# A recommendation tower on eight cores: seven layer 2 weight loads held for nine gathers, twelve gathers behind the pause, one group's layer 1 packed into one tile, and the last tile summed by VectorE alone

## The chip, the cores and the metric

The kernel runs on one Trainium2 chip, on all 8 cores, each with 128 of the 1024 rows and its own copy of the weights and tables. Cores 0 to 3 are on one die, cores 4 to 7 on the other. The cores exchange nothing. A run's time is the device time of the slowest core, in microseconds (us). A change of under 2% is hardly told from no change for this kernel.

## The reference

Every row looks up 39 embeddings of 16 floats. They go through two interaction layers, whose outputs, with 16 dense inputs, go through three dense layers to one number a row.

```python
# M = 39 fields, D = 16, S = 128 maps
def _cin_layer(x0, xk, W, b):
    out = jnp.einsum('bhd,bmd,shm->bsd', xk, x0, W) + b[None, :, None]
    return jax.nn.relu(out)
x1 = _cin_layer(x0, x0, W1, b1)          # layer 1
x2 = _cin_layer(x0, x1, W2, b2)          # layer 2
p1 = x1.sum(axis=-1)
p2 = x2.sum(axis=-1)
z = jnp.concatenate([p1, p2], axis=-1)
...
h = jnp.concatenate([z, dense_ctx], axis=1)
h = jnp.maximum(h @ W_top1 + b_top1, 0.0)    # 272 -> 512
h = jnp.maximum(h @ W_top2 + b_top2, 0.0)    # 512 -> 256
y = h @ W_top3                               # 256 -> 1
```

## The kernel before

**Tiles and groups.** A tile is 8 rows times 16 embedding elements, 128 columns. There are 16 tiles (0 to 15) in six groups: group 0 is tiles 0 and 1, group 1 is tiles 2 and 3, group 2 tiles 4 to 6, group 3 tiles 7 to 9, group 4 tiles 10 to 12, group 5 tiles 13 to 15. Each group needs gathers (indirect DMAs that GpSimd issues, L361) of its embeddings: 6, 6, 8, 8, 8 and 8 of them, 44 in all, issued in that order.

**The way of a group** (1 to 5): when its last gather has landed, SyncE, which issues all other DMAs, writes the embeddings to HBM twice over (`circle`, L330), waits for that, and reads them back shifted (`pairs` and `near`, L340 and L341, six DMAs). GpSimd (VectorE for group 1) multiplies them in three pieces (`form_pairs`, L281). TensorE turns the embeddings (`turn_x0`, L406), and runs layer 1 as seven chunks (`layer1`, L436, two instructions each). ScalarE applies bias and relu and rounds (`first_maps`, L555 and L558), VectorE makes the low half (`maps_to_low`, L657). Only then may the group's first tile start layer 2. `turn_x0` waits for all six DMAs of its group.

**Layer 2** of a tile is ten blocks q of TensorE, three matmuls each (L460 to L462), into a ring of five PSUM banks. ScalarE scales seven of them by the embeddings (`scale`, L549), VectorE multiplies and adds the other three onto ScalarE's (`macs`, L614, L611 to L617). GpSimd adds some of ScalarE's seven results pairwise (`add_block`, L372), VectorE sums what is left in four quarters (`fold`, L631), during the next tile, ScalarE takes the relu (`relu_x2`, L565) and TensorE sums over the embedding elements (`sum_rows`, L468).

**What sets the order.** Each engine works through its own queue in order. GpSimd's is the list `POOL_WORK`, written out by hand: ("gather", n) issues the next n gathers, ("add", t, n) is one `add_block` of tile t, ("pairs", g, n) a piece of group g, ("hold",) waits for the first block of layer 2 of tile 0 (the pause). Where the chunks of layer 1 go is set by `PLANS`: a group is NEXT, DENSE or SPREAD. DENSE puts `turn_x0` and all seven chunks into the tile ahead of the group's first one, SPREAD puts `turn_x0` and six chunks two tiles ahead (the turn after block 0, chunk 0 after block 1) and the seventh chunk one tile ahead. Before, group 2 is DENSE and groups 3 to 5 are SPREAD.

**The start.** SyncE issues the first loads, then waits for the first six gathers (`gathered[0]`) and issues the eight layer 2 weight loads 2 to 9. VectorE puts group 0's embeddings apart, TensorE spreads them (`spread_x0`, L423, signals `spread`), ScalarE copies `near` (L577), VectorE forms the pairs of group 0, TensorE runs layer 1. ScalarE rounds weight blocks as they come (`w2_to_high`, L570), VectorE takes the rest (`w2_to_low`, L258).

**The end.** Tile 15's sum: TensorE adds three of its blocks through an identity matrix (`sum_last`, L506), VectorE adds two of them first (`pair_last`, L640) and reduces the bank (`fold_last`, L646). Then come `sum_rows`, the second half of the first dense layer (L523), the second dense layer (L528, its bias L526), and the last one.

## Time and profile before

| what | value |
|---|---|
| three runs, median (lowest to highest) | 200.15 us (199.77 to 202.34) |
| the profiled execution, its own time | 200.26 us |
| its span, from first to last instruction of the slowest core (core 1) | 198.4 us |
| spans of cores 0 to 7 | 183.8, 198.4, 189.3, 197.7, 183.9, 182.2, 184.8, 182.4 us |
| busy on core 1: TensorE, VectorE, ScalarE, GpSimd | 86%, 65%, 69%, 67% |

The profiled execution's time is 1.86 us more than the span of its slowest core. A row of the timeline gives the start and the duration in us, the engine, the line of the kernel, the operation, what it writes and reads with shapes, the count, and in brackets how long the engine had been idle and what released it. A duration of several instructions in one row includes their overlap. "remote" and "another core or an unknown queue" stand where the profile has no record of what released the engine.

### The profile page before, as it was taken

What the parts mean: (1) busy time and instruction counts of PE and PEld (TensorE: products, weight loads), DVE (VectorE), ACT (ScalarE), POOL (GpSimd) and SP (SyncE); (2) the same over time, 40 slices, a digit from 0 to 9 for tenths busy, and PEclk for the clock granted to TensorE, in tenths of its full rate; (3) what the DMA queues carried; (4) which work ended last, traced back from release to release, by engine and by line L of the source; (5) the groups of instructions that cost most, each with busy time, mean ns of one, the idle gap of its engine ahead of it and who ended that gap; (6) DMA issues with size and microseconds to landing.
All of it is one profiled execution on the core that took longest, in us unless ns stands there. A gap on an engine that the chain in (4) does not pass through costs nothing.

```text
span 198.4 us, 2588 instructions; the slowest of 8 cores (182.2 to 198.4 us)
## 1 busy us (share of the span) xinstructions
PE 170.5 (86%) x703; PEld 128.7 (65%) x703; DVE 129.9 (65%) x297; ACT 137.3 (69%) x477; POOL 132.9 (67%) x108
## 2 busy tenths in 40 slices
PE   0994579996009999999999999999999999999984
PEld 0783458774007866777776877776777768878661
DVE  0250818692082966799579977779965698898721
ACT  3114228962235956998779997799987799999520
POOL 4788007778859833988788898825998475768500
PEclk9999579999655999999999999999999999999999
DMA  4839353014925990000176000185000000000000
GB/s 98 227 96 244 102 118 70 8 8 101 175 48 104 195 238 24 0 2 6 26 140 144 5 0 5 26 175 109 0 0 0 0 0 5 2 0 0 0 0 0
DMA packets 11406, 12.41 MB, mean 63 GB/s; under 512 B 2699, under 2 KB 9851, under 8 KB 11392
## 3 DMA queue, kind: packets, MB, share of 16 engines
q1 hardware_dynamic: 9984, 11.92, 26.7%
q0 software_dynamic: 1408, 0.34, 2.1%
q8 instruction: 5, 0.08, 0.2%
q14 instruction: 9, 0.07, 0.2%
HBM read 11.67 MB, written 0.57 MB: 62 GB/s over the span
## 4 chain that ended last, share of the span: by engine, by line
PE 66%; ACT 10%; DVE 8%; another core or an unknown queue 7%; issue 4%; DMA 3%; SPq 1%; DVEq 0%; ACTq 0%
PE y_bank L460 17%; PE y_bank L462 15%; PE y_bank L461 15%; PE x_bank L436 12%; ACT scaled L549 7%; DMA w_parts<-in_w 3%; DVE scaled L614 2%; PE p_bank L468 2%; DVE x_sum L631 1%; PE y_bank L506 1%; DVE pairs L281 1%; ACT x_high L558 1%; ACT x_bank L555 1%; PE y_bank L528 1%
## 5 line engine op out<-in xcount | busy, mean ns | idle before, releaser
L549 ACT ACTIVATE scaled<-y_bank,x 128x128 f32<-128x128 f32 x432 | 122.7, 607 | 29.0 <-PE y_bank L462 22.7
L614 DVE SCALAR_TENSOR_TENSOR scaled<-y_bank,x,scaled 128x128 f32<-128x128 f32 x192 | 72.1, 446 | 37.5 <-PE y_bank L462 17.1
L460 PE MATMUL y_bank<-w_high,x_low 128*128 128x512 f32 (+1 forms) x160 | 73.7, 460 | 13.1 <-DVE x_low L657 13.1
L372 POOL TENSOR_TENSOR scaled<-scaled 128x512 f32<-128x512 f32 x46 | 59.5, 1295 | 24.2 <-DVE scaled L614 20.7
L462 PE MATMUL y_bank<-w_high,x_high 128*128 128x512 f32 (+1 forms) x160 | 63.2, 395 | 0.0
L461 PE MATMUL y_bank<-w_low,x_high 128*128 128x512 f32 (+1 forms) x160 | 63.2, 395 | 0.0
L361 POOL DMA_INDIRECT emb<-in_table,idx x44 | 47.1, 1070 | 22.1 <-PE y_bank L462 10.8
L460 PEld LDWEIGHTS y_bank<-w_high,x_low 128*128 128x128 f32 x160 | 30.7, 192 | 24.2 <-DVE x_low L657 14.0
L631 DVE TENSOR_REDUCE x_sum<-scaled 128x32 f32<-128x640 f32 (+4 forms) x60 | 40.5, 698 | 0.0
L461 PEld LDWEIGHTS y_bank<-w_low,x_high 128*128 128x128 f32 x160 | 30.9, 193 | 8.4
L462 PEld LDWEIGHTS y_bank<-w_high,x_high 128*128 128x128 f32 x160 | 30.7, 192 | 6.9
L436 PE MATMUL x_bank<-pairs,w_parts 117*128 117x384 f32 (+3 forms) x84 | 32.3, 491 | 2.9 <-DVE pairs L281 2.6
L281 POOL TENSOR_TENSOR pairs<-pairs,near 117x1152 f32<-117x1152 f32 (+1 forms) x12 | 25.2, 2126 | 4.8 <-DMA near<-circle 4.8
L436 PEld LDWEIGHTS x_bank<-pairs,w_parts 117*128 117x128 f32 (+1 forms) x84 | 17.6, 213 | 7.9 <-issue 4.2
L412 PE MATMUL y_bank<-sel 117*117 117x468 f32 x33 | 9.8, 463 | 5.3 <-ACT sel L573 5.3
L412 PEld LDWEIGHTS y_bank<-sel 117*117 117x117 f32 x33 | 7.5, 234 | 6.8 <-ACT sel L573 5.3
L565 ACT ACTIVATE x<-x_sum 128x128 f32<-128x128 f32 x16 | 7.0, 440 | 4.0 <-DVE x_sum L646 2.2
L570 ACT ACTIVATE w_high<-scaled 128x512 fp32r<-128x512 f32 (+1 forms) x10 | 6.1, 627 | 4.6 <-DMA scaled<-in_w 4.3
L555 ACT ACTIVATE x_bank<-x_bank,b_col 128x384 f32<-128x384 f32 (+1 forms) x6 | 3.4, 559 | 6.9 <-PE x_bank L436 6.9
L468 PEld LDWEIGHTS p_bank<-row_sum,x 128*128 128x128 f32 x32 | 5.2, 188 | 4.1 <-ACT x L565 3.3
L657 DVE TENSOR_TENSOR x_low<-x_bank,x_high 128x384 fp32r<-128x384 f32 (+1 forms) x6 | 3.0, 506 | 5.5 <-ACT x_high L558 5.5
L468 PE MATMUL p_bank<-row_sum,x 128*128 128x8 f32 x32 | 5.5, 244 | 1.2 <-ACT x L565 1.2
(56 smaller groups left out, 57.3 us busy)
## 6 DMA issues: line engine op xcount, KB each, us to landing
pairs<-circle SPq DMA_DIRECT2D x8, 409.5 KB
scaled<-in_w SPq DMA_DIRECT2D x9, 256.0 KB
pairs<-circle SPq DMA_DIRECT2D x4, 351.0 KB
wt<-in_W_top SPq DMA_DIRECT2D x2, 512.0 KB
w_parts<-in_w SPq DMA_DIRECT2D x1, 819.0 KB
emb<-in_table,idx POOLq DMA_INDIRECT x44
near<-circle SPq DMA_DIRECT2D x12, 58.5 KB
pairs<-circle SPq DMA_DIRECT2D x2, 273.0 KB
```

Of the source, the lines that this page charges most:

```text
L281: return engine.tensor_tensor(out, far, base, ALU.mult)
L361: pool.indirect_dma_start(emb[:, n * D:(n + 1) * D], None, a["table"], bass.IndirectOffsetOnAxis(ap=idx[:, n:n + 1].bitcast(U32), axis=0)) ...
L372: pool.tensor_tensor(here, here, there, ALU.add).then_inc(pool_added, 1)
L412: pe.matmul(y_bank[0:JM, RING - 1, 0:4 * JM], sel[:, 0, :], sel[:, 0:4, :].rearrange("p c n -> p (c n)"), start=True, stop=True)
L436: mm = pe.matmul(x1_bank[:, 0:used[g]], w1_sum[0:rows, c, :], pairs[0:rows, g % 2, c, 0:used[g]], start=(c == 0), stop=(c == CH - 1))
L460: pe.matmul(dst, low, w2_high[:, cols], start=True, stop=False)
L461: pe.matmul(dst, high, w2_low[:, cols], start=False, stop=False)
L462: mm = pe.matmul(dst, high, w2_high[:, cols], start=False, stop=True)
L468: pe.matmul(p2_bank[:, t * per_tile:(t + 1) * per_tile], x2[:, t % 2, :], row_sum[:, :], start=True, stop=True).then_inc(p2_summed, 1)
L549: ins = act.activation(field(t, n, k), y_bank[:, q % RING, k * S:(k + 1) * S], ACT.Copy, scale=x0[:, g % 2, u * M + m:u * M + m + 1])
L614: ins = dve.scalar_tensor_tensor(out=block, in0=y_bank[:, q % RING, k * S:(k + 1) * S], scalar=x0[:, g % 2, u * M + m:u * M + m + 1], in1= ...
L631: dve.tensor_reduce(x2_sum[:, t % 2, cols], slots(t)[:, cols, pool_adds(t):, :], AX_XY, ALU.add).then_inc(reduced, 1)
```

## The change

Five things are altered. SyncE issues weight load 2 at once, and loads 3 to 9 only when the first six gathers and three more (`half_gathered`, the first half of group 1's) have landed. GpSimd's list has twelve gathers behind the pause instead of sixteen, and the later entries stand in another order. Group 3 is DENSE. ScalarE rounds weight blocks 6 and 7 behind the first maps instead of only 7. Tile 15's sum is one VectorE instruction over the four blocks left by GpSimd, the three matmuls through the identity and `pair_last` go, the bias of the second dense layer moves ahead of the last `sum_rows`, and the relu of tile 13 and its `sum_rows` move to the end of tile 15.

```diff
-    POOL_WORK = [("gather", 12), ("bias",), ("hold",), ("gather", 16), ("add", 1, 1), ("add", 1, 2),
-                 ("pairs", 2, 0), ("pairs", 2, 1), ("pairs", 2, 2),
...
+    POOL_WORK = [("gather", 12), ("bias",), ("hold",), ("gather", 12), ("add", 1, 1), ("add", 1, 2),
+                 ("add", 2, 1), ("add", 2, 2), ("pairs", 2, 0), ("pairs", 2, 1), ("gather", 2), ("pairs", 2, 2), ("gather", 2),
...
         SMALL = 16 * 3
+        HALF = gathers[1] // 2
...
-        PLANS = {1: NEXT, 2: DENSE}
+        PLANS = {1: NEXT, 2: DENSE, 3: DENSE}
...
             sp.dma_start(bias[:, :], a["b2"]).then_inc(bias_in, 16)
+            w2_load(2)
             sp.wait_ge(gathered[0], 16 * gathers[0])
-            for q in range(2, NQ):
+            sp.wait_ge(half_gathered, 16 * HALF)
+            for q in range(3, NQ):
                 w2_load(q)
             for g in range(1, NGR):
                 n = gathers[g] * D
-                sp.wait_ge(gathered[g], 16 * gathers[g])
+                sp.wait_ge(gathered[g], 16 * (gathers[g] - (HALF if g == 1 else 0)))
...
-                                            ).then_inc(gathered[g], 16)
+                                            ).then_inc(half_gathered if 0 <= n - gather0[1] < HALF else gathered[g], 16)
...
-                    if q == SUM_AFTER and t >= 2:
+                    if q == SUM_AFTER and 2 <= t < NT - 1:
                         sum_rows(t - 2)
...
-            for c in range(3):
+            for c in range(H1 // P):
                 if c == 2:
                     pe.wait_ge(act_scaled, NA * NT - 2)
+                if c == 3:
+                    pe.wait_ge(act_scaled, NA * NT - 1)
                 top_x1(c)
-            for n in LAST_BLOCKS:
-                sum_last(n)
-            top_x1(3)
-            sum_rows(NT - 2)
-            sum_rows(NT - 1)
+            pe.wait_ge(dve_read, NV * NT)
+            pe.matmul(h2_bank, bt2_ones[:, H2:H2 + ROWS], bt2_ones[:, 0:H2], start=True, stop=False)
+            for t in range(NT - 3, NT):
+                sum_rows(t)
...
-            for q in range(2, 7):
+            for q in range(2, 6):
                 w2_to_high(q)
             act.wait_ge(small_in, SMALL)
             first_maps(0)
-            w2_to_high(7)
+            for q in range(6, 8):
+                w2_to_high(q)
...
-                    if t >= 2 and n == RELU_AFTER:
+                    if t >= 2 and n == (RELU_AFTER if t < NT - 1 else NA - 1):
                         relu_x2(t - 2)
...
             def fold_last():
-                dve.wait_ge(last_summed, 1)
+                t = NT - 1
+                dve.wait_ge(act_scaled, NA * NT)
+                dve.wait_ge(dve_read, NV * NT)
+                dve.wait_ge(pool_added, pool_steps(NT))
                 dve.wait_ge(folded, NT - 2)
-                dve.tensor_reduce(x2_sum[:, (NT - 1) % 2, :], last_bank.rearrange("p (s k) -> p s k", k=MB),
-                                  AX_X, ALU.add).then_inc(reduced, 1)
+                dve.tensor_reduce(x2_sum[:, t % 2, :], slots(t)[:, :, pool_adds(t):, :],
+                                  AX_XY, ALU.add).then_inc(reduced, 1)
```

GpSimd's queue from the pause on, before. "DMA emb" is a gather, "scaled" an addition, "pairs" a piece of a group, 117x1152 twice and 78x384 once for each group; the first pieces below are group 2's, the second group 3's, the third group 4's.

```order
L361 DMA emb<-in_table,idx 117x16 x16
L372 TENSOR_TENSOR scaled<-scaled 128x512 x2
L281 TENSOR_TENSOR pairs<-pairs,near 117x1152 x2
L281 TENSOR_TENSOR pairs<-pairs,near 78x384
L361 DMA emb<-in_table,idx 117x16 x4
L372 TENSOR_TENSOR scaled<-scaled 128x512 x4
L281 TENSOR_TENSOR pairs<-pairs,near 117x1152 x2
L281 TENSOR_TENSOR pairs<-pairs,near 78x384
L372 TENSOR_TENSOR scaled<-scaled 128x512 x2
L361 DMA emb<-in_table,idx 117x16 x4
L372 TENSOR_TENSOR scaled<-scaled 128x512 x3
L361 DMA emb<-in_table,idx 117x16 x4
```

Here group 4's eight gathers (the 29th to the 36th) are the four behind group 2's pieces and the four two rows behind group 3's, ahead of tile 5's three additions.

The same stretch of GpSimd's queue, after:

```order
L358 DMA emb<-in_table,idx 117x16 x12
L369 TENSOR_TENSOR scaled<-scaled 128x512 x4
L276 TENSOR_TENSOR pairs<-pairs,near 117x1152 x2
L358 DMA emb<-in_table,idx 117x16 x2
L276 TENSOR_TENSOR pairs<-pairs,near 78x384
L358 DMA emb<-in_table,idx 117x16 x2
L369 TENSOR_TENSOR scaled<-scaled 128x512 x4
L358 DMA emb<-in_table,idx 117x16 x4
L369 TENSOR_TENSOR scaled<-scaled 128x512 x2
L276 TENSOR_TENSOR pairs<-pairs,near 117x1152 x2
L276 TENSOR_TENSOR pairs<-pairs,near 78x384
L358 DMA emb<-in_table,idx 117x16 x4
```

Now tile 2's two additions stand ahead of group 2's pieces, group 3's gathers end between and behind these, and group 4's last four gathers stand behind tile 5's two additions and behind all of group 3's pieces.

TensorE's queue at the end, from the first dense layer to the second, before:

```order
L495 MATMUL y_bank<-p,wt 128x128
L506 MATMUL y_bank<-scaled,blocks_ident 128x512 x3
L494 MATMUL y_bank<-dense,wt_dense 128x128
L495 MATMUL y_bank<-p,wt 128x128
L468 MATMUL p_bank<-row_sum,x 128x8 x2
L523 MATMUL x_bank<-p,wt 128x128 x2
L523 MATMUL y_bank<-p,wt 128x128 x2
L528 MATMUL y_bank<-wt,h 128x256 x3
L526 MATMUL y_bank<-bt_ones 128x256
L528 MATMUL y_bank<-wt,h 128x256
```

And after:

```order
L492 MATMUL y_bank<-p,wt 128x128
L491 MATMUL y_bank<-dense,wt_dense 128x128
L492 MATMUL y_bank<-p,wt 128x128
L501 MATMUL y_bank<-bt_ones 128x256
L465 MATMUL p_bank<-row_sum,x 128x8 x3
L507 MATMUL x_bank<-p,wt 128x128 x2
L507 MATMUL y_bank<-p,wt 128x128 x2
L510 MATMUL y_bank<-wt,h 128x256 x4
```

The three products through the identity are gone from between the two halves, and the bias product has moved from between the last layers to ahead of the row sums.

## Rows read from the trace of the kernel before

**Rows 1.** Spans and mean granted TensorE clock, by core.

```profile
core 1: 198.4 us, clock 0.948
core 5: 182.2 us, clock 0.995
```

**Rows 2.** Chain of work that ended last, core 1: start, duration, what.

```profile
29.39 0.50 PE y_bank L460
...
45.78 9.00 another core or an unknown queue
...
59.14 0.79 PE y_bank L460
...
71.02 1.29 PE x_bank L436 x4
...
81.40 0.50 PE y_bank L460
...
90.62 0.65 PE x_bank L436 x2
...
117.73 0.65 PE x_bank L436 x2
...
186.93 2.59 PE y_bank L506 x6
189.55 0.70 DVE x_sum L646
...
193.90 0.62 PE y_bank L526 x2
```

**Rows 3.** The same chain of core 5.

```profile
22.12 0.50 PE y_bank L460
...
65.14 0.50 PE y_bank L460
```

**Rows 4.** Timeline of core 1, ScalarE.

```profile
17.64 0.38 ACT L577 ACTIVATE near<-y_bank 117x256 f32<-117x256 f32 x1 [6.77 <-remote]
...
54.89 1.01 ACT L549 ACTIVATE scaled<-y_bank,x 128x128 f32<-128x128 f32 x3 [1.73 <-remote]
```

**Rows 5.** Timeline of core 1, TensorE, the end of tile 1.

```profile
46.67 0.34 PE L462 MATMUL y_bank<-w_high,x_high 128*128 128x384 f32 x1
```

**Rows 6.** Timeline of core 5, ScalarE, the start.

```profile
14.78 0.39 ACT L577 ACTIVATE near<-y_bank 117x256 f32<-117x256 f32 x1 [3.34 <-PE y_bank L423]
...
18.37 1.29 ACT L570 ACTIVATE w_high<-scaled 128x512 fp32r<-128x512 f32 x2 [1.60 <-DMA scaled<-in_w]
...
20.74 0.45 ACT L555 ACTIVATE x_bank<-x_bank,b_col 128x256 f32<-128x256 f32 x1
```

**Rows 7.** Timeline of core 1, GpSimd.

```profile
13.96 1.19 POOL L361 DMA_INDIRECT emb<-in_table,idx  x1 [0.27 <-issue]
...
51.84 1.00 POOL L361 DMA_INDIRECT emb<-in_table,idx  x1 [0.27 <-issue]
...
93.64 0.99 POOL L361 DMA_INDIRECT emb<-in_table,idx  x1 [0.27 <-issue]
94.66 1.31 POOL L372 TENSOR_TENSOR scaled<-scaled 128x512 f32<-128x512 f32 x1
...
110.16 6.33 POOL L281 TENSOR_TENSOR pairs<-pairs,near 117x1152 f32<-117x1152 f32 x3 [0.63 <-DMA near<-circle]
...
184.97 1.28 POOL L372 TENSOR_TENSOR scaled<-scaled 128x512 f32<-128x512 f32 x1 [0.17 <-POOL scaled L372]
```

**Rows 8.** Timeline of core 1, SyncE's DMA issues.

```profile
12.28 3.84 SPq L308 DMA_DIRECT2D scaled<-in_w  x8
```

**Rows 9.** Timeline of core 5, VectorE.

```profile
47.18 1.49 DVE L614 SCALAR_TENSOR_TENSOR scaled<-y_bank,x,scaled 128x128 f32<-128x128 f32 x4
...
63.80 0.82 DVE L631 TENSOR_REDUCE x_sum<-scaled 128x32 f32<-128x640 f32 x1 [3.55 <-POOL scaled L372]
```

**Rows 10.** Timeline of core 5, TensorE, the start of tile 2.

```profile
42.30 0.50 PE L460 MATMUL y_bank<-w_high,x_low 128*128 128x512 f32 x1 [1.68 <-DVE x_low L657]
```

More of the change, by code:

```diff
@@ L79, in build @@
     assert NQ == 2 * RING and S == P and BANK % used[0] == 0
-    POOL_WORK = [("gather", 12), ("bias",), ("hold",), ("gather", 16), ("add", 1, 1), ("add", 1, 2),
-                 ("pairs", 2, 0), ("pairs", 2, 1), ("pairs", 2, 2),
-                 ("gather", 4), ("add", 2, 1), ("add", 2, 2), ("add", 3, 1), ("add", 3, 2),
-                 ("pairs", 3, 0), ("pairs", 3, 1), ("pairs", 3, 2),
-                 ("add", 4, 1), ("add", 4, 2), ("gather", 4),
-                 ("add", 5, 1), ("add", 5, 2), ("add", 5, 3), ("gather", 4),
-                 ("add", 6, 1), ("add", 6, 2), ("add", 6, 3),
-                 ("pairs", 4, 0), ("pairs", 4, 1), ("pairs", 4, 2),
-                 ("add", 7, 1), ("add", 7, 2), ("gather", 4),
+    POOL_WORK = [("gather", 12), ("bias",), ("hold",), ("gather", 12), ("add", 1, 1), ("add", 1, 2),
+                 ("add", 2, 1), ("add", 2, 2), ("pairs", 2, 0), ("pairs", 2, 1), ("gather", 2), ("pairs", 2, 2), ("gather", 2),
+                 ("add", 3, 1), ("add", 3, 2), ("add", 4, 1), ("add", 4, 2), ("gather", 4),
+                 ("add", 5, 1), ("add", 5, 2), ("pairs", 3, 0), ("pairs", 3, 1), ("pairs", 3, 2), ("gather", 4),
+                 ("add", 6, 1), ("add", 6, 2), ("add", 6, 3), ("gather", 4),
+                 ("add", 7, 1), ("add", 7, 2), ("pairs", 4, 0), ("pairs", 4, 1), ("pairs", 4, 2), ("gather", 4),
                  ("add", 8, 1), ("add", 8, 2), ("add", 8, 3),
@@ L183, in build @@
         gathered = [sem(f"gathered{g}") for g in range(NGR)]
+        half_gathered = sem("half_gathered")
         circle_out = [sem(f"circle_out{g}") for g in range(NGR)]
@@ L222, in build @@
         h1_by_dve = sem("h1_by_dve")
-        last_summed = sem("last_summed")
-        last_paired = sem("last_paired")
         y_step = sem("y_step")
@@ L239, in build @@
         h2_bank = y_bank[:, 3, 0:H2]
-        last_bank = y_bank[:, 0, :]
-        LAST_BLOCKS = [3, 6, 4]
         y_row_bank = y_bank[0:1, RING - 1, 0:ROWS]
@@ L524, in _ @@
             for k in range(H1 // P):
-                if k == H1 // P - 1:
-                    pe.matmul(h2_bank, bt2_ones[:, H2:H2 + ROWS], bt2_ones[:, 0:H2], start=False, stop=False)
                 pe.wait_ge(h1_by_dve if k % 2 else h1_by_act, k // 2 + 1)
-                mm = pe.matmul(h2_bank, h1[:, k, :], wt2[:, k, :], start=(k == 0), stop=(k == H1 // P - 1))
+                mm = pe.matmul(h2_bank, h1[:, k, :], wt2[:, k, :], start=False, stop=(k == H1 // P - 1))
             mm.then_inc(top_sum, 1)
@@ L632, in fold, with fold_last @@
                                   AX_XY, ALU.add).then_inc(reduced, 1)
-            def pair_last():
+            def fold_last():
                 t = NT - 1
-                here, there = scaled[:, t % BUFFERS, 4, :], scaled[:, t % BUFFERS, 5, :]
-                dve.wait_ge(act_scaled, NA * t + 6)
+                dve.wait_ge(act_scaled, NA * NT)
                 dve.wait_ge(dve_read, NV * NT)
-                dve.tensor_tensor(here, here, there, ALU.add).then_inc(last_paired, 1)
-            def fold_last():
-                dve.wait_ge(last_summed, 1)
+                dve.wait_ge(pool_added, pool_steps(NT))
                 dve.wait_ge(folded, NT - 2)
-                dve.tensor_reduce(x2_sum[:, (NT - 1) % 2, :], last_bank.rearrange("p (s k) -> p s k", k=MB),
-                                  AX_X, ALU.add).then_inc(reduced, 1)
+                dve.tensor_reduce(x2_sum[:, t % 2, :], slots(t)[:, :, pool_adds(t):, :],
+                                  AX_XY, ALU.add).then_inc(reduced, 1)
             def copy_x0(g):
@@ L700, in _ @@
                         macs(t, *n)
-                    if what == "behind" and t == NT - 1 and n[0] == 2:
-                        pair_last()
                     if what == "behind" and t == 0 and n[0] == 0:
```

12 lines of the change are left out of this document (removed).

## The prediction

> **What bounds the kernel now.** I read the spans of the cores first. Core 1 sets the time with 198.4 us, core 5 does the same work in 182.2 [rows 1]. So the first question is where the 16.2 us lie, and the chain of waits of both cores answers it. Layer 2 of tile 0 starts at 29.39 on core 1 and at 22.12 on core 5; tile 2 at 59.14 and at 42.30; tile 4 at 81.40 and at 65.14 [rows 2, 3, 10]. After tile 4 both need 117.0 us (198.4 less 81.4, 182.2 less 65.1). The whole difference is made ahead of tile 4: 7.3 us before tile 0, 9.6 more in tiles 0 and 1, and 0.6 given back in tiles 2 and 3.
>
> The timelines show what is missing there. ScalarE's copy of `near`, which waits only for the first bank that TensorE spreads, starts at 14.78 on core 5 and at 17.64 on core 1 [rows 4, 6]. TensorE's last matmul of tile 1 starts at 46.67 on core 1 and takes 0.34 us, but ScalarE takes up that block only at 54.89, "remote" [rows 4, 5]. So TensorE had done the work and its signal reached the others some 8 us late; the chain puts 9.00 us of it down to an unknown queue [rows 2]. Both stretches end shortly after a run of gathers: the last one in the second stretch starts at 51.84 [rows 7]. In the first the eight weight loads are issued from 12.28 on, beside gathers 7 to 12 [rows 7, 8]; in the second group 2's `pairs` transfers run beside gathers 9 to 16 of the sixteen. From tile 4 on TensorE bounds: from group 3's first chunk at 90.62 to group 4's at 117.73 lie 27.1 us [rows 2] with 30 blocks of layer 2 and 7 chunks of 0.65, so a block costs 0.75 us all told, and a tile without chunks 7.5.
>
> **Part 1, the weight loads.** The three gathers more are gathers 7 to 9. The ninth starts at 13.96 [rows 7]. The sixth started 4.4 us earlier and had landed by 12.28, when the loads were issued [rows 8], about 2.7 us after its start; so loads 3 to 9 are now issued from 16.7 on. The spreading, over by about 16 on core 5, then has no loads beside it. On core 1 that removes the late start of `near` and of layer 1. But the loads come later, and ScalarE must round blocks 3, 4 and 5 ahead of group 0's maps. On core 5 the third load, issued 0.9 us behind the first, was taken up at 18.37 after a wait for the DMA, 6 us after 12.4 [rows 6]. Block 5 is now the third: 22.7, plus 0.6 for rounding. The maps stood at 20.74 and tile 0 1.4 behind them [rows 3, 6], so tile 0 starts at 24.6: 2.5 us later than core 5 before, 4.8 earlier than core 1 before. Bounds on core 1: 22.1 if the loads land faster, 29.4 if the signals stay late. I take 24.6, since only the loads' own landing is certain to be in the way. Issue of load 2 alone costs SyncE half a microsecond that waits for nothing, and loads 6 and 7, rounded behind the maps, are wanted by blocks 6 and 7 of tile 0, over 4 us later: nothing. Behind the waiting SyncE stand group 1's transfers, whose gathers land later anyway.
>
> **Part 2, twelve gathers.** A gather takes 1.27 us of GpSimd (1.00 and 0.27 idle, rows 7). The pause opens 1.3 us after tile 0 starts, at 25.9, and twelve gathers end at 41.1. Group 2's eighth gather is where it was in the queue. What goes is four gathers beside group 2's transfers: 5.1 us of overlap. I expect most of the second stretch of late signals to go with it. With core 5's pace (42.30 less 22.12) tile 2 starts at 44.8. GpSimd now adds for tile 2 ahead of group 2's pieces: the second addition needs VectorE's second block of tile 2, done at 48.7 on core 5 [rows 9], now 51.2, so it ends at 52.5, and the first piece (6.33 for three [rows 7], 2.7 for the first by its size) at 55.2. From group 2's first chunk to tile 4 lie 10.4 us on core 1 (71.02 to 81.40, rows 2): tile 4 at 65.6. In return VectorE's wait of 3.55 us for GpSimd's additions ahead of tile 4 [rows 9] is gone. For signals still late in part I add a quarter of the 9.0 us: 67.8 on the slowest core, against 81.40: **-13.6**. Bounds: 65.6, and 81.4.
>
> **Part 3, GpSimd's queue behind tile 4, with group 3 dense.** TensorE's work is only moved: chunks of tiles 5 and 6 all go to tile 6. What counts is who comes late. I work it out at core 1's old positions. TensorE reached group 3's first chunk at 90.62; a tile later, without chunks, it is 98.1. GpSimd ended four gathers at 94.6 and began tile 5's first addition at 94.66 [rows 7]; the second follows and ends at 97.4, and then come group 3's pieces, the first ready at 100.1, all at 103.7. TensorE waits 2.0 us. From there to the turn of group 4 in tile 8 lie 7 chunks and 19 blocks, 18.8 us, and 0.4 us of wait for the maps, since dense ones end close to the next tile: 119.3. Group 4's last four gathers now stand behind group 3's pieces: the fourth starts at 103.7 and 4 us, 107.7. Before, it started at 93.64 and the group's transfers had landed at 110.16, when GpSimd stopped waiting for them [rows 7]: 16.5 us later. So they land at 124.2 now, 4.9 us after TensorE wants them, where before it had several us to spare. Group 4's first piece is ready another 2.7 later: its first chunk at 126.9 instead of 117.73, **+9.1**. Bounds: +2.4 (only the first wait and the maps) and +9.1; I take +8.7, as a lightly loaded queue could land it half a microsecond earlier. Group 5's gathers are issued behind group 4's pieces as before in kind, and TensorE is now as late as they are: nothing.
>
> **Part 4, the end.** GpSimd's last addition ends at 186.25 [rows 7], VectorE's reduction of the bank at 190.24, after six instructions through the identity [rows 2]. Now VectorE reduces 16 numbers for each of 128 maps in one instruction, 2048 elements. 640 take 0.82 us [rows 9], 512 take 0.70 [rows 2], about 1 ns an element: 2.25. It starts at 186.5, behind three quarters of tile 14's sum, and ends at 188.75: 1.5 us. The bias product of 0.62 [rows 2] stood between the second layer's halves with its operands long there; it now hides behind VectorE's sum. Together **-2.1**. The relu and row sum of tile 13, moved behind the last blocks, fit in the same 2.25 us. Bounds: -0.9 (if the row sums queue behind the bias) and -2.5.
>
> **Sum.** -13.6 + 8.7 - 2.1 = -7.0. The profiled execution took 200.26 us (span 198.4 and 1.86 around it), 0.1 above the median of the runs: 193.3 us.
>
> A page speaks against part 1 and part 2. By the row, ScalarE took up a finished block at 54.89, 8 us late, while transfers were heavy. The Trainium skill, SBUF — State Buffer, section "SBUF: two separate sides", says that engine ports and DMA ports are disjoint, so that neither slows the other. By that rule the late signals are not the transfers' doing, holding loads frees nothing, and the time is that of the second rival below, 206.9; by the reading of the rows it is 193.3. Core 5 has the same transfers and no late signal, which bears the page out for a core of its die; that only core 1 is late beside them, and just then, speaks for the other.
>
> **Rivals.**
> First, the signals are late in the second stretch as before: group 2's own transfers are still there, and the first two thirds of the gathers too. Then tile 0 to tile 4 take 52.0 us as before: -4.8 + 8.7 - 2.1 = +1.8, 202.1 us. For it: the chain shows the 9.00 us begin at 45.78, about when SyncE turns to group 2. Against: the wait ends with the last gather, and that is 5 us earlier now. Chance 0.22.
> Second, slower: the signals are late with any run of gathers, loads or not. Then tile 0 starts at 29.4 again, nothing comes back ahead of tile 4, and group 4's late transfers in tile 8 are paid in full: +8.7 - 2.1 = +6.6, 206.9 us. It decides from the point at which the start gives back less than 2.6 us. For it: both stretches end within about 2 us of the last gather. Against: the first six gathers have no such wait. Chance 0.14.
> Third, group 4's transfers are not late, because they land faster without others beside them or TensorE is slower to arrive: the price of part 3 is 2.0, and the time 200.26 - 13.6 + 2.0 - 2.1 = 186.6. Against: the 16.5 us are from a stretch with little else in the queue. Chance 0.12.
>
> **How the numbers follow.** My forecast has 0.52, with 189.5 to 196.5 of its own (full recovery of the start, or 5 us of it lost). Forecast and third rival are faster by over 2%, but for a rest of 0.02: 0.62. The first rival is within 2% of 200.15, about what a measurement can tell from no change, and so is the rest: 0.24. The second is slower: 0.14. The range reaches from the third rival to the first, 186.5 to 202.5; it leaves out the second.
>
> **What the changed profile would show.** Weight loads issued near 16.7; `near` at about 14.8 on core 1 too; tile 0 near 24.6; TensorE's blocks of tile 1 taken up within a microsecond; tile 4 near 68; TensorE idle for 2 us ahead of group 3's first chunk and for about 5 us in tile 8 ahead of the turn, released by `near`'s transfer; the last reduction with 2048 elements in 2.25 us. I am wrong if the late signals come back in other places, beside the gathers that now stand between group 2's pieces and behind group 3's, where layer 1 hands over to the maps; or if tile 8 shows no wait.

## The result, and the profile after

| | median us | lowest to highest | runs |
|---|---|---|---|
| before | 199.96 | 199.28 to 202.34 | 4 |
| after | 210.13 | 207.82 to 210.91 | 4 |

The change makes the kernel slower: ratio 1.05, 95% interval 1.036 to 1.064. Forecast were 193.3 us, with a range of 186.5 to 202.5. The profiled execution took 210.91 us (before: 200.26). In some executions, of the kernel before too, two or four cores are granted only some 0.8 of the clock over the whole span (two or four cores in each of the four behind the 210.13 us, cores 6 and 7 in the profiled one; and four of the six behind g's median below), which says nothing of the change, so I read cores 1 and 5, as before.

Spans and mean granted clock of the kernel after, to hold against [rows 1]:

```profile
core 1: 207.7 us, clock 0.918
core 5: 196.3 us, clock 0.939
core 7: 209.1 us, clock 0.815
```

Core 1 lost 9.3 us and core 5 lost 14.1. Where, shows TensorE's timeline of core 1 at the first matmul of tiles 0, 2, 4 and 9 (start, duration, instruction, idle time before it and what ended it):

```profile
29.19 0.50 PE L457 MATMUL y_bank<-w_high,x_low 128*128 128x512 f32 x1 [1.48 <-DVE x_low L635]
...
53.88 0.80 PE L457 MATMUL y_bank<-w_high,x_low 128*128 128x512 f32 x1 [5.15 <-DVE x_low L635]
...
76.70 0.50 PE L457 MATMUL y_bank<-w_high,x_low 128*128 128x512 f32 x1 [0.31 <-DVE x_low L635]
...
135.99 0.48 PE L457 MATMUL y_bank<-w_high,x_low 128*128 128x512 f32 x1
```

In the kernel before, tile 9 starts here:

```profile
127.05 0.48 PE L460 MATMUL y_bank<-w_high,x_low 128*128 128x512 f32 x1
```

With 29.39, 59.14 and 81.40 from [rows 2], three stretches come out. The start to tile 4 is 4.7 us shorter on core 1 (forecast 13.6 on the slowest core). Tiles 4 to 8 take 59.3 us in place of 45.6: 13.7 longer (forecast 8.7). From tile 9 to the end it is 71.7 in place of 71.4: 0.3 longer (forecast 2.1 shorter). -4.7 + 13.7 + 0.3 = +9.3. On core 5 tile 4 starts at 65.46; the forecast for a core without late signals was 65.6, and before it was 65.14.

**The start.** ScalarE's copy of `near` on core 1, to hold against the first of [rows 4], and SyncE's seven weight loads there, against [rows 8]:

```profile
19.38 0.38 ACT L559 ACTIVATE near<-y_bank 117x256 f32<-117x256 f32 x1 [7.35 <-remote]
```

```profile
16.32 3.17 SPq L303 DMA_DIRECT2D scaled<-in_w  x7
```

The loads are held as planned, from 12.28 to 16.32. But `near` is not earlier for it: 19.38 where it was 17.64. ScalarE had been waiting since 12.0; on core 5 the same signal came at 14.73, before the first held load goes out at 16.32. So on core 1 it was late already while no held load was on its way, and tile 0 stays at 29.2.

**Tiles 4 to 8.** The chain of waits of core 1, as far as it concerns groups 3 and 4:

```profile
91.43 1.29 POOL scaled L369
...
101.60 1.00 POOL emb L358
102.86 2.47 DMA emb<-in_table,idx
106.20 3.82 DMA circle<-emb
112.32 8.85 DMA near<-circle
121.24 2.64 POOL pairs L276
124.01 1.62 PE x_bank L433 x2
```

GpSimd ends tile 5's second addition at 92.7, which is where I had put it (97.4, less the 4.7 that everything is earlier). The last of group 4's four late gathers starts at 102.86 (forecast 107.7 less 4.7, 103.0). Group 4's transfers have landed at 121.2, 18.4 us after that start, where before it was 16.5 [rows 7]. The 1.9 us more lie in the write of the embeddings: the reads back go out 7.2 us after the last gather starts, in place of 5.1. Not every core has it; in the same execution the landing takes 16.1 us on core 3 and 15.7 on core 0.

TensorE on core 1, at group 3's first chunk, at the turn of group 4 in tile 8, and at its first chunk:

```profile
95.47 0.98 PE L433 MATMUL x_bank<-pairs,w_parts 117*128 117x384 f32 x1 [2.49 <-POOL pairs L276]
...
121.21 0.54 PE L403 MATMUL x_bank<-ident,near 39*128 39x39 f32 x3 [5.63 <-DMA near<-circle]
...
122.70 0.63 PE L459 MATMUL y_bank<-w_high,x_high 128*128 128x512 f32 x1
124.01 1.62 PE L433 MATMUL x_bank<-pairs,w_parts 117*128 117x384 f32 x2 [0.68 <-POOL pairs L276]
```

Both waits that were forecast are there: 2.49 for 2.0, and 5.63 for 4.9. What was not forecast stands in the durations: a layer 2 matmul takes 0.63 us where it takes 0.39 to 0.40 elsewhere, and the chain counts one chunk (two instructions) with 1.62 where it had 0.65 [rows 2]. The same stretch by windows (length, TensorE's busy time with its instructions, granted clock, DMA share, GB/s):

```profile
115.40:121.20 5.80, 0.18 (x1) 0.81 0.62 126
121.20:129.20 8.00, 7.31 (x17) 0.50 0.00 0
129.20:136.00 6.80, 6.80 (x30) 1.00 0.13 15
```

Behind the wait TensorE works at 0.50 of its clock (1.2 of 2.4 GHz) for 8 us and does 17 instructions there, against 30 in the 6.8 us that follow.

**The end.** The chain of core 1, to hold against the last lines of [rows 2]:

```profile
195.29 2.30 DVE x_sum L624
...
197.97 0.61 PE p_bank L465 x2
...
198.93 1.22 PE x_bank L507 x4
...
201.01 3.43 PE y_bank L510 x8
```

VectorE's single reduction takes 2.30 us; 2.25 were forecast. But TensorE's clock is at a half from 197.5 on, and the eight instructions of the second dense layer take 3.43 us, where before they took 1.99 (1.35 and 0.64, on either side of the bias); there the clock stood at 1.00 from 184 to 194. The windows of core 1 after:

```profile
194.00:197.50 3.50, 3.50 (x18) 1.00 0.00 0
197.50:204.30 6.80, 6.00 (x19) 0.50 0.00 0
```

### The profile page after: what moved, and what is told of

The parts are those of the page before. It is cut to its first block, busy times and chain, and to the rows that moved or that the text cites. A ratio compares the mean times of both kernels' runs of the same rounds, so it can differ in the third digit from the quotient of the medians.

```text
span 209.1 us, 2573 instructions; the slowest of 8 cores (196.3 to 209.1 us)
## 1 busy us (share of the span) xinstructions
PE 186.7 (89%) x697; PEld 145.6 (70%) x697; DVE 133.0 (64%) x296; ACT 142.0 (68%) x477; POOL 132.1 (63%) x107
## 4 chain that ended last, share of the span: by engine, by line
PE 59%; POOL 14%; DMA 12%; DVE 6%; issue 4%; ACT 3%; SPq 2%; DVEq 0%; POOLq 0%
PE y_bank L457 16%; PE y_bank L458 15%; PE y_bank L459 15%; PE x_bank L433 9%; POOL emb L358 6%; POOL pairs L276 5%; DMA near<-circle 5%; DVE scaled L597 3%; DMA scaled<-in_w 2%; DMA emb<-in_table,idx 2%; POOL scaled L369 2%; DMA circle<-emb 2%; PE y_bank L510 2%; ACT scaled L531 2%; DVE x_sum L614 1%
## 5 line engine op out<-in xcount | busy, mean ns | idle before, releaser
L531 ACT ACTIVATE scaled<-y_bank,x 128x128 f32<-128x128 f32 x432 | 126.9, 511 | 38.0 <-PE y_bank L459 36.7
L457 PE MATMUL y_bank<-w_high,x_low 128*128 128x512 f32 (+1 forms) x160 | 80.9, 506 | 5.4 <-DVE x_low L635 5.4
L458 PE MATMUL y_bank<-w_low,x_high 128*128 128x512 f32 (+1 forms) x160 | 69.3, 433 | 0.0
L459 PE MATMUL y_bank<-w_high,x_high 128*128 128x512 f32 (+1 forms) x160 | 69.2, 432 | 0.0
L358 POOL DMA_INDIRECT emb<-in_table,idx x44 | 47.3, 1075 | 17.2 <-issue 10.5
L457 PEld LDWEIGHTS y_bank<-w_high,x_low 128*128 128x128 f32 x160 | 35.4, 221 | 16.2 <-DVE x_low L635 6.3
L458 PEld LDWEIGHTS y_bank<-w_low,x_high 128*128 128x128 f32 x160 | 35.6, 222 | 9.6 <-issue 4.2
L459 PEld LDWEIGHTS y_bank<-w_high,x_high 128*128 128x128 f32 x160 | 35.5, 222 | 6.8
L433 PE MATMUL x_bank<-pairs,w_parts 117*128 117x384 f32 (+3 forms) x84 | 35.0, 525 | 2.0 <-POOL pairs L276 1.9
L433 PEld LDWEIGHTS x_bank<-pairs,w_parts 117*128 117x128 f32 (+1 forms) x84 | 17.9, 218 | 7.4 <-issue 4.6
L253 DVE TENSOR_TENSOR w_low<-scaled,w_high 128x512 fp32r<-128x512 f32 (+1 forms) x10 | 6.6, 691 | 2.0 <-ACT w_high L552 2.0
L403 PE MATMUL x_bank<-ident,near 39*128 39x39 f32 x16 | 2.4, 259 | 5.4 <-DMA near<-circle 5.4
```

The source lines that it names most:

```text
L253: return engine.tensor_tensor(w2_low[:, cols], w2_raw(q), w2_high[:, cols].bitcast(F32), ALU.subtract)
L358: pool.indirect_dma_start(emb[:, n * D:(n + 1) * D], None, a["table"], bass.IndirectOffsetOnAxis(ap=idx[:, n:n + 1].bitcast(U32), axis=0)) ...
L433: mm = pe.matmul(x1_bank[:, 0:used[g]], w1_sum[0:rows, c, :], pairs[0:rows, g % 2, c, 0:used[g]], start=(c == 0), stop=(c == CH - 1))
L457: pe.matmul(dst, low, w2_high[:, cols], start=True, stop=False)
L458: pe.matmul(dst, high, w2_low[:, cols], start=False, stop=False)
L459: mm = pe.matmul(dst, high, w2_high[:, cols], start=False, stop=True)
```

## The experiments

Twelve kernels were run. In the table "late core" is the slowest core of the die whose signals are late in that execution (cores 0 to 3 on some chips, 4 to 7 on others), and the times are those of its trace. The kernel before had a median of 199.4 to 200.2 us in each set of runs. The sets ran on different chips, so differences of under 2 us between them are better read from the columns of the traces.

| kernel | late core | tile 4 starts | tiles 4 to 8 | last block to end | median us |
|---|---|---|---|---|---|
| before | 1 | 81.4 | 45.6 | 15.0 | 199.96 |
| after | 1 | 76.7 | 59.3 | 15.3 | 210.13 |
| a held loads alone | 5 | 79.8 | 45.6 | 15.0 | 199.66 |
| b queue and dense group 3 alone | 7 | 75.1 | 59.0 | 14.9 | 207.96 |
| c new end alone | 7 | 80.7 | 45.6 | 15.0 | 199.64 |
| d after, group 4's gathers early | 7 | 77.3 | 53.2 | 15.1 | 203.61 |
| e four gathers behind group 2's pieces | 1 | 78.3 | 51.4 | 14.9 | 205.06 |
| f four gathers ahead of group 2's pieces | 3 | 75.0 | 45.6 | 15.0 | 193.98 |
| g gathers 7 to 12 behind the spreading | 3 | 76.6 | 45.6 | 15.0 | 206.41 (195.42 profiled) |
| h after, TensorE busy in the waits | 1 | 76.1 | 56.3 | 15.0 | 206.38 |
| i both splits, f and g | 3 | 75.3 | 45.6 | 14.9 | 194.07 |
| k dense group 3 alone | 3 | 80.3 | 45.1 | 14.9 | 199.40 |
| m f, new end, wide work ahead of the wait | 0 | 74.3 | 45.6 | 17.9 (13.8 on core 3) | 196.78 |
| p d and h together | 5 | 75.4 | 51.4 | 16.2 | 201.30 |

### The three parts, one by one: a, b, c

**a**, the held loads alone (with the lines that these need, and the rounding of blocks 6 and 7, as the diff of the change has them):

```diff
+w2_load(2)
 sp.wait_ge(gathered[0], 16 * gathers[0])
-for q in range(2, NQ):
+sp.wait_ge(half_gathered, 16 * HALF)
+for q in range(3, NQ):
...
```

> The kernel before with part 1 alone: weight loads 3 to 9 wait for nine gathers, load 2 goes early, blocks 6 and 7 are rounded behind the maps. Theory G (the late signals of the first stretch go with the gathers, whatever the loads do): tile 0 starts at 29 on core 1 as in both kernels, the second stretch keeps its late signals because sixteen gathers stand in one run, tile 4 starts near 81, and the time is 199 to 201 us, ratio 1.00. Theory L, that of the prediction (the loads beside the gathers make the signals late): tile 0 of core 1 starts at 24.6 and the time is about 195 us.

Measured: 199.66 us (198.66 to 200.79, 6 runs) beside 199.49. On core 7 of its trace the seven loads go out at 16.70, and tile 0 starts at 29.40:

```profile
16.70 3.16 SPq L310 DMA_DIRECT2D scaled<-in_w  x7
```

```profile
29.40 0.51 PE L464 MATMUL y_bank<-w_high,x_low 128*128 128x512 f32 x1 [1.48 <-DVE x_low L662]
```

On the slow cores part 1 does nothing. That falsifies the reading on which 4.8 us of the forecast stood. On the other die it costs something that the slower cores hide: tile 0 starts there at 23.6 to 26.3, and at 22.2 to 23.1 in c, which ran on the same chip with the loads as before.

The late signal need not be the one for `near`. Here `near` starts between 15.1 and 16.2 on the four cores of the late die; what is late is VectorE's start on the pairs of group 0, which waits for the last bank of the spreading, on core 7:

```profile
20.77 1.82 DVE L283 TENSOR_TENSOR pairs<-y_bank,near 117x768 f32<-117x768 f32 x2 [5.77 <-remote]
```

**b**, GpSimd's new list and group 3 in tile 6, alone:

```diff
-POOL_WORK = [("gather", 12), ("bias",), ("hold",), ("gather", 16), ("add", 1, 1), ("add", 1, 2),
+POOL_WORK = [("gather", 12), ("bias",), ("hold",), ("gather", 12), ("add", 1, 1), ("add", 1, 2),
+             ("add", 2, 1), ("add", 2, 2), ("pairs", 2, 0), ("pairs", 2, 1), ("gather", 2), ("pairs", 2, 2), ("gather", 2),
...
-PLANS = {1: NEXT, 2: DENSE}
+PLANS = {1: NEXT, 2: DENSE, 3: DENSE}
```

> The kernel before with parts 2 and 3 alone: GpSimd's new list (twelve gathers behind the pause) and group 3's layer 1 in tile 6. Theory G: these edits hold nearly the whole change, -5 ahead of tile 4 and +13.7 in tiles 4 to 8 on core 1, so 208 to 209 us, and tile 4 starts at 76 to 77 there. Rival: the 5 us of the start were the held loads' doing; then tile 4 starts near 81 and the time is 213 to 214 us.

Measured: 207.96 us (207.15 to 209.22, 6 runs), 8.5 above the kernel before in the same runs. On its core 7 tile 4 starts at 75.12 and tile 9 at 134.08:

```profile
75.12 0.49 PE L457 MATMUL y_bank<-w_high,x_low 128*128 128x512 f32 x1 [0.31 <-DVE x_low L654]
```

```profile
134.08 0.48 PE L457 MATMUL y_bank<-w_high,x_low 128*128 128x512 f32 x1
```

The whole of the gain at the start and the whole of the loss behind it are in this part.

**c**, the new end alone (its last lines as the diff of the change has them; here TensorE's part):

```diff
...
-for n in LAST_BLOCKS:
-    sum_last(n)
-top_x1(3)
+pe.wait_ge(dve_read, NV * NT)
+pe.matmul(h2_bank, bt2_ones[:, H2:H2 + ROWS], bt2_ones[:, 0:H2], start=True, stop=False)
+for t in range(NT - 3, NT):
+    sum_rows(t)
```

> The kernel before with the new end alone: VectorE sums tile 15 in one reduction, the bias product ahead of the second layer. Theory of the prediction: -2.1, 198 us. Theory of the clock (TensorE falls to half its clock while it waits for VectorE and does the top layers at that level): the gain is given back, 200 to 201 us, and the granted clock stands at 0.5 in the last 6 us of the span.

Measured: 199.64 us (198.84 to 203.26, 6 runs) beside 199.49. The end gives nothing, and on core 7 the clock falls at 186.5 and stays at a half for the 6.8 us that follow, as the theory of the clock has it:

```profile
183.00:186.50 3.50, 3.50 (x18) 1.00 0.00 0
186.50:193.30 6.80, 6.40 (x23) 0.50 0.00 0
```

### What makes the signals late: g, e, f, i

**g** leaves the loads where they were in the kernel before, beside the spreading, and moves the gathers instead:

```diff
-POOL_WORK = [("gather", 12), ("bias",), ("hold",),
+POOL_WORK = [("gather", 6), ("spread",), ("gather", 6), ("bias",), ("hold",),
...
+                if what == "spread":
+                    pool.wait_ge(spread, CHUNK_BANKS)
```

> The kernel before with gathers 7 to 12 held until TensorE has spread the maps of group 0; the weight loads stay where they were, beside the spreading. Theory G: no core's copy of near is late any more, it starts near 15 on all eight, and tile 0 starts near 22 to 24 on the slow cores too, as against 29; what comes behind may be later, since group 1's gathers are. Theory L (the loads make the signals late): near starts near 17.6 on the slow cores as before, and tile 0 near 29.

Measured: `near` starts between 14.4 and 15.4 on all eight cores and tile 0 between 21.8 and 23.0. Core 1, a core of the die that was late in the kernel before on that chip (ScalarE, VectorE, TensorE, SyncE):

```profile
15.04 0.38 ACT L579 ACTIVATE near<-y_bank 117x256 f32<-117x256 f32 x1 [3.35 <-PE y_bank L425]
```

```profile
16.51 1.82 DVE L281 TENSOR_TENSOR pairs<-y_bank,near 117x768 f32<-117x768 f32 x2 [1.27 <-PE y_bank L425]
```

```profile
22.36 0.49 PE L462 MATMUL y_bank<-w_high,x_low 128*128 128x512 f32 x1 [1.48 <-DVE x_low L659]
```

```profile
12.64 3.65 SPq L308 DMA_DIRECT2D scaled<-in_w  x8
```

Eight loads go out beside the spreading, and no signal is late. a and g together show that in the first stretch the late signals go with gathers 7 to 12: without the loads beside the spreading they stay, without the gathers they are gone. In a the loads go out while VectorE still waits, so whether they add to it there is open; on core 1 of the changed kernel `near` was late before any held load went out. Nor are gathers enough by themselves: in g the six run from 16.7 to 25.6 on core 1, beside layer 1, and ScalarE takes up the maps at 21.0, as soon as the last chunk is done.

The second stretch pays for it: tile 2 starts at 51.9 to 55.4 on cores 0 to 3, 30 to 33 us after tile 0. On cores 4 to 7 it is 24.6 to 26.6 us after, where the kernel before had 20.2, so some 4 to 6 us of this come from group 1's later gathers and not from late signals. The profiled execution took 195.42 us.

**e** and **f** are the kernel before with twelve gathers behind the pause and group 3's four behind or ahead of group 2's pieces:

```diff
-("gather", 16), ("add", 1, 1), ("add", 1, 2), ("pairs", 2, 0), ("pairs", 2, 1), ("pairs", 2, 2), ("gather", 4),
+("gather", 12), ("add", 1, 1), ("add", 1, 2), ("pairs", 2, 0), ("pairs", 2, 1), ("pairs", 2, 2), ("gather", 8),   # e
+("gather", 12), ("add", 1, 1), ("add", 1, 2), ("gather", 4), ("pairs", 2, 0), ("pairs", 2, 1), ("pairs", 2, 2), ("gather", 4),   # f
```

> The kernel before with group 3's four gathers taken out of the run of sixteen and put behind group 2's pieces, nothing else: twelve gathers behind the pause, but group 3 still spread over tiles 5 and 6. Theory G (the second stretch is as long as the run of gathers): the slowest core starts tile 4 about 5 us earlier than before, near 76, and group 3's pieces and group 4's transfers stay in time, so 195 to 196 us. Rival S (a full GpSimd queue: tile 2's additions come 5 us later and hold VectorE in tile 3): the gain is spent there, 199 to 201 us.

> The same four gathers, put behind tile 1's second addition and ahead of group 2's pieces, where GpSimd idles for 3 us on the slowest core. Theory G in its strict form (TensorE's signals are late while any gather is in progress): they end as late as before, tile 2 starts at 59 and the time is 199 to 200 us. Rival (the break in the run lets the signals through, and four gathers beside group 2's transfers cost nothing): 195 us.

Measured: **e** 205.06 us (203.95 to 214.01, 6 runs), slower than both theories had it; **f** 193.98 us (193.74 to 194.40, 6 runs) beside 200.18 (199.23 to 215.90, 7 runs), the fastest of all. In e the gathers push tile 2's additions to 74.0, and VectorE waits for them with its sum of tile 2, and behind that sum stands the low half of group 2's maps, on which tile 4 waits:

```profile
76.93 0.82 DVE L631 TENSOR_REDUCE x_sum<-scaled 128x32 f32<-128x640 f32 x1 [4.86 <-POOL scaled L372]
77.66 0.55 DVE L657 TENSOR_TENSOR x_low<-x_bank,x_high 128x384 fp32r<-128x384 f32 x1
```

Tile 4 is 3.1 us earlier than before all the same. What makes e slower lies behind it (51.4 us for 45.6 in tiles 4 to 8): group 4's last gather starts 19.9 us after tile 4 where it was 12.2, its transfers land late for tile 8, and TensorE waits there twice, on core 1:

```profile
115.79 0.38 PE L406 MATMUL x_bank<-ident,near 39*128 39x39 f32 x3 [1.00 <-DMA near<-circle]
...
118.60 1.32 PE L436 MATMUL x_bank<-pairs,w_parts 117*128 117x384 f32 x2 [1.54 <-POOL pairs L281]
```

In f the same four gathers fill the time in which GpSimd waits for group 2's transfers (6.98 us in e), on core 3:

```profile
53.91 1.00 POOL L361 DMA_INDIRECT emb<-in_table,idx  x1 [0.27 <-issue]
57.31 6.32 POOL L281 TENSOR_TENSOR pairs<-pairs,near 117x1152 f32<-117x1152 f32 x3 [2.40 <-DMA near<-circle]
```

They cost nothing there, tile 2 starts at 53.67 on that core although the last gather starts at 53.91, and the five microseconds of the shorter run arrive at the end. So the strict form of theory G is wrong: a short run of four behind a break does not hold the signals as the long one does.

**i** makes both splits (the two diffs above).

> The kernel before with both breaks: gathers 7 to 12 held until the maps of group 0 are spread, and the four gathers of group 3 behind tile 1's second addition, so that twelve stand behind the pause. Theory G (late signals last as long as a run of gathers on the slow cores): tile 0 at 22 to 23 on all cores, tile 2 about 6 us after the last of the twelve gathers, near 49 on the slowest, and the time is 188 to 190 us. Rival (what counts in the second stretch is how late group 1's gathers and group 2's transfers come): tile 2 stays at 54 and the time is 193 to 195 us.

Measured: 194.07 us (190.52 to 195.16, 5 runs). Tile 0 comes at 22 to 24 on all cores, but on core 3 tile 2 still starts at 55.7, 15 us after the last of the run of twelve started; on core 1 it is 51.5. The four gathers behind the break run to 54.6 on core 3, which by itself would speak for the strict form of theory G again, against what f showed. The 6 us gained ahead of tile 0 are mostly spent before tile 2, and the "6 us after the last gather" of the expectation does not hold. What ends the second stretch is not settled by these runs.

### What tiles 4 to 8 lost: k, d, h, p

**k** has the one line of group 3's plan.

```diff
-PLANS = {1: NEXT, 2: DENSE}
+PLANS = {1: NEXT, 2: DENSE, 3: DENSE}
```

> The kernel before with group 3's layer 1 in tile 6 alone, GpSimd's list as before. Theory P (the price of the maps that end close to the next tile): 0.4 us, 200 to 201 us. Rival D (seven chunks in one tile starve ScalarE and VectorE and are a cost of their own, part of the 4 us that tiles 4 to 7 lost): 202 to 204 us.

Measured: 199.40 us (198.53 to 200.37, 6 runs) beside 199.41; tiles 4 to 8 take 45.1 us on core 3, half a microsecond less than before. Seven chunks in one tile cost nothing as long as the pieces are there. The loss comes with GpSimd's order; the new order without the dense group was not run.

**d** is the changed kernel with one run of four gathers moved forward:

```diff
-("add", 3, 1), ("add", 3, 2), ("add", 4, 1), ("add", 4, 2), ("gather", 4),
-("add", 5, 1), ("add", 5, 2), ("pairs", 3, 0), ("pairs", 3, 1), ("pairs", 3, 2), ("gather", 4),
+("add", 3, 1), ("add", 3, 2), ("gather", 4), ("add", 4, 1), ("add", 4, 2), ("gather", 4),
+("add", 5, 1), ("add", 5, 2), ("pairs", 3, 0), ("pairs", 3, 1), ("pairs", 3, 2),
```

> The changed kernel with group 4's last four gathers moved from behind group 3's pieces into GpSimd's idle stretch ahead of tile 4's additions, all else equal. Theory W (the wait for group 4's transfers and TensorE's half clock behind it cost about 10 us in tile 8): tile 8 of core 1 takes 11 to 12 us in place of 21.4, group 3's first chunk comes up to 1 us later, and the time is 200 to 202 us. Rival Q (GpSimd is so full from tile 4 on that any gather put ahead delays additions and pieces by its own time): tile 6 grows by 5 us, and the time is 205 to 207 us.

Measured: 203.61 us (202.91 to 203.94, 4 runs), 6.5 below the changed kernel, in between the two. No wait for `near` is left; GpSimd's pieces are late instead, in both places, here on core 7:

```profile
96.25 2.90 PE L433 MATMUL x_bank<-pairs,w_parts 117*128 117x384 f32 x4 [2.64 <-POOL pairs L276]
...
119.46 1.11 PE L433 MATMUL x_bank<-pairs,w_parts 117*128 117x384 f32 x2 [1.77 <-POOL pairs L276]
```

and the clock falls behind the second of these waits too, from 120.0 to 123.4:

```profile
120.00:123.40 3.40, 3.40 (x9) 0.50 0.00 0
```

**h** leaves the order as it is and gives TensorE matmuls that nothing reads ahead of the late pieces:

```diff
+def keep_warm(times):
+    for n in range(times):
+        pe.matmul(x0_bank[:, 256:512], w2_high[:, 0:P], w2_high[:, 0:256], start=True, stop=True)
...
+WARM = {(3, 0): 10, (4, "x0"): 24, (4, 0): 4}
...
+keep_warm(WARM.get((g, task), 0))
```

> The changed kernel with TensorE kept busy in the waits: 10 matmuls of 256 columns that nothing reads ahead of group 3's first chunk, 24 ahead of group 4's turn in tile 8, 4 ahead of its first chunk. Theory K (of the 10 us that tile 8 is longer, about 4 are TensorE at half its clock behind the wait, and of tile 6's 4 about 1.5): the granted clock stays at 1 in tiles 6 to 9 and the time falls by 4 to 6 us, to 204 to 206 us. Rival (the waits alone make the loss; blocks at half clock are hidden behind the late pieces): 209 to 211 us, as the changed kernel.

Measured: 206.38 us (205.37 to 208.61, 6 runs), 3.7 below the changed kernel, on another chip. The clock stays at 1 through tile 6, and in tile 8 it is at a half for 3.4 us in place of 10 (core 1):

```profile
112.00:121.60 9.60, 6.45 (x44) 1.00 0.47 94
121.60:125.00 3.40, 3.40 (x8) 0.50 0.00 0
```

Tiles 4 to 8 take 3.0 us less, but the clock accounts for only part of it. From group 4's first chunk to tile 9 it is 11.1 us in place of 12.0, which is 0.9. The other 2.1 lie ahead of that chunk, and there GpSimd's order sets the time as before: the last gather starts 26.2 us after tile 4 in both, and the transfers land 16.2 us later in place of 18.4. Landings scatter that much among the cores of the changed kernel (15.7 to 19.0; 16.2 to 16.9 in h), and whether the edit has a part in that is not shown.

**p** has both edits, of d and of h.

> The changed kernel with both repairs of part 3 that were run one by one: group 4's last gathers in GpSimd's idle stretch ahead of tile 4 (6.5 us), and TensorE kept busy ahead of the late pieces (3.7 us). If the two costs are apart, the time is 199.5 to 200.5 us. If the half clock was for the most part a follower of the wait in tile 8, which the first repair already shortened, the second adds little: 202 to 203.5 us. What is then left above the 194.0 us of the kernel that leaves group 3's pieces early is TensorE's wait for group 3's first piece in tile 6 and for group 4's in tile 8.

Measured: 201.30 us (201.05 to 206.53, 6 runs), 2.3 below d; 201.3 lies between the two cases named. The trace (core 5) shows why it is not less: with group 4's transfers in time, the 24 matmuls stand in the way themselves, 3 us with no wait behind them. No half clock is left in tiles 4 to 8: from group 4's first chunk to tile 9 it is 9.5 us, as in the kernel before, where d had 11.1 on core 7.

```profile
112.77 3.02 PE L410 MATMUL x_bank<-w_high 128*128 128x256 f32 x24
115.73 0.38 PE L404 MATMUL x_bank<-ident,near 39*128 39x39 f32 x3
```

### The end once more: m

**m** is f with the new end and six wide matmuls between the first products of the top layers:

```diff
+if c % 2:
+    pe.wait_ge(dve_read, NV * (NT - 1) + 2)
+    for n in range(2 + c // 2 * 2):
+        pe.matmul(y_bank[:, 0, :], w2_high[:, 0:P], w2_high[:, 0:BANK], start=True, stop=True)
```

> The kernel with the four gathers ahead of group 2's pieces (194.0 us) and the new end, with six matmuls of 512 columns that nothing reads between the first products of the top layers, so that TensorE has wide work ahead of its wait. Theory of the clock: the granted clock stays at 1 through the end and the new end gives the 1.5 to 2.1 us that were forecast, 192.0 to 192.5 us. Rival (the end is bound by the chain of hand-overs, not by the clock): 193.5 to 194.5 us.

Measured: 196.78 us (196.06 to 218.10, 4 runs), slower than f. But its cores differ. On core 3 the clock stays up and 13.8 us pass from the last block to the end, 1.2 fewer than in the kernel before; on core 0, the slowest, it is at a half from 180.5 on and they are 17.9:

```profile
180.00:189.00 9.00, 6.89 (x36) 1.00 0.00 0
```

```profile
180.50:190.00 9.50, 9.10 (x28) 0.50 0.00 0
```

The theory of the clock holds, and my remedy was none. With the six wide matmuls in it, the new end is worth 1.2 us where the clock stays up (cores 1, 3 and 7), nothing where it falls late (15.1 to 15.4 us on cores 2, 5 and 6), and costs 3 where it falls early (cores 0 and 4). On core 0 the clock falls while TensorE is busy without a break, in the small products of the first dense layer, so a wait is not needed for it. Why one core keeps the clock and another does not stays open.

## Why the prediction was wrong

**Part 1, failed.** The step reads: "On core 1 that removes the late start of `near` and of layer 1." It removed neither. I had tied the late signals to the weight loads since both stand between 12 and 17; so do the gathers, and a and g part the two. Tile 0 was forecast at 24.6 and came at 29.2 [rows 2 has 29.39]: 4.6 us of the sum.

I also read all 7.3 us of core 1's late tile 0 as late signals. VectorE starts on the pairs at 20.81 there and at 16.27 on core 5, which is 4.5 us. The other 2.7 are layer 1 itself, the same 14 instructions at half the clock behind the wait; and tile 2 on core 1 begins at half the clock too. In the kernel before, core 1 first, then core 5:

```profile
21.90:28.00 6.10, 6.00 (x14) 0.54 0.32 68
59.10:65.30 6.20, 6.16 (x15) 0.52 0.57 107
```

```profile
17.30:20.70 3.40, 3.26 (x14) 1.00 0.97 270
```

The second rival said just this of tile 0 ("the signals are late with any run of gathers, loads or not"), though "any run" is too strong after g and f.

The page that I weighed in this place, the Trainium skill, SBUF — State Buffer, section "SBUF: two separate sides", says that engine ports and DMA ports are disjoint. For the held loads the runs agree: with eight of them beside the spreading, `near` starts at 15.04, as on an undisturbed core. By that rule nothing was to be had from holding them, and I should have given it more than 0.14.

**Part 2, half right.** Twelve gathers in place of sixteen were to bring tile 2 from 29.8 to 20.2 us behind tile 0; they brought it to 24.7, which is 5.1 of 9.6 us. That is the time of four gathers, 5.1 us, so the stretch got shorter by what was taken from the run and kept its other half. From tile 2 to tile 4 it took 22.8 us where I had 20.8 and another 2.2 for late signals: the pace was right. Together the start gave 4.7 in place of 13.6. What failed is the step "I expect most of the second stretch of late signals to go with it". Core 5, with no late signals, met the forecast of tile 4 to 0.1 us, but with some luck: its tile 0 came 1.2 us sooner than the 24.6 forecast, and on core 4 of the same die tile 4 starts at 70.2.

**Part 3, right in mechanism and too small.** Both waits are where they were said to be. The sum was +8.7 and measured +13.7. Of the 5.0 missing, 2.3 lie ahead of group 4's first chunk: from tile 4's start it comes after 47.3 us, before after 36.3, so 11.0 for 8.7, most of it core 1's landing of 18.4 us for 16.5. The other 2.7 lie behind it (12.0 us to tile 9, before 9.3), where TensorE works at a half of its clock. No term of mine had that: I priced a wait at its own length, and here it also costs the work behind it. The windows of core 1 above, 14 instructions of layer 1 in 6.00 us for 3.26, had the price in the trace of the kernel before. That it can be had back, p shows (9.5 us for d's 11.1), and h for 0.9 us of it. My upper bound of 9.1 was no bound, since it left out this term and the scatter of the landing.

**Part 4, wrong in sign.** The durations it named were right (2.30 for 2.25, the bias hidden) and the gain of 2.1 did not come. The clock, at 1.00 through the end of the kernel before, is at a half there in the changed one, and c shows that this comes with the new end. c: nothing gained; m: 1.2 us where the clock held. That it is the loss of the six wide products through the identity which brings the clock down is argued and not shown: m put six wide matmuls back, and the clock held on three cores of eight.

**The balance.** The likeliest case had 13.6 against 8.7, and the truth was 4.7 against 13.7. The second rival's sum was 206.9 with a start that gives nothing back; adding what the runs show, 200.3 - 4.7 + 13.7 + 0.3 = 209.6 for core 1, with the 1.86 around the span in it. The measured median is 210.1. That the second rival came nearest is in part luck: it put the start at nothing where 4.7 us came back, and part 3 at 8.7 where it cost 13.7.

The runs also show what the change contained: f takes its one good edit, twelve gathers in a row behind the pause in place of sixteen, puts the four others where GpSimd would be idle, and leaves the rest of its list alone: 194.0 us, 6 below the kernel before and 16 below the changed one.

## What to carry to other kernels

Two things that start together (here loads and gathers) are told apart by moving one of them, and until that is done a gain that rests on one of them deserves no more than an even chance. When work is moved back in a queue of an engine that is nearly full, look for every later group in that queue and check its own deadline: the first in the row was 2.5 us late, the second 5.6. A wait of TensorE of several microseconds is to be priced with the work behind it at half the clock, and work that "only" keeps it busy should be counted before it is taken away.

## What the hardware showed

- TensorE's signals are late on one die only, and which die it is differs from chip to chip: cores 1 and 3 in the kernel before shown here, cores 5 and 7 with the same kernel in the runs of a to d and of p (mostly 196 to 199 us against 181 to 187 on the other die). Cores of the late die differ too: in the kernel before, core 0 starts tile 0 at 22.4 and core 1 at 29.4.
- They are late with a long run of indirect gathers (12 or 16 here) in progress, not with plain loads of 256 KB alone, and not with g's six gathers beside layer 1 or f's four behind a break. What in the gathers does it stays open.
- The granted clock fell to 0.50 behind a wait of 5.6 us in which TensorE did one instruction, and stayed there for 8 us of full work behind it; in d, behind a wait of 1.8 us, it fell for 3.4 us on core 7 and stayed at 1.00 on core 5, behind a wait just as long; on core 0 of m it fell with no wait. At the half, a layer 2 matmul takes 0.63 us for 0.39.
- Of two cores with the same program and m's end, one kept its clock and one lost it for 10 us, a difference of 4.1 us in the last stretch.
